# Halved first loads, a weight's low part on VectorE, cross values by transfers and a ternary step on GpSimd, in a decoder layer

## What was changed

The first loads of the input and of the query weight go in two transfers each, and the first query multiplies half by half. The gate weight's low part is computed on VectorE, and VectorE and ScalarE take some operations in another order. Four transfers within SBUF replace the selection products, the loads behind them on that queue now wait for `vx` instead of `o1`, and the wait for `vbd` goes from the first transposes to the first probabilities times values. The first ternary step runs on GpSimd, in four quarters of two operations each.

```diff
-            load(xT_in[0][:, :, :], xt[0], "xT0_in")
+            for kc in range(KC):
+                load(xT_in[0][:, kc, :], xt[0, :, kc, :], ("xT0_in", "xT0_in1")[kc])
...
-            load(pick[:, :, :].rearrange("p a b -> p (a b)"), c_pick, "pick_in")
-            eng.wait_ge(S["o1"], 1)
+            done(eng, "vx_sb", 0)
+            for s in range(2):
+                for h in range(2):
+                    load(vx_by_row[h * SEQ:(h + 1) * SEQ, s, :], vx[s * SEQ:(s + 1) * SEQ, :], "vd")
             load(w2_raw.rearrange("p (k n) -> p k n", k=FC), w2.rearrange(chunks, k=FC), "w2_in")
...
             def first_query():
-                landed(eng, "xT0_in")
-                landed(eng, "qw_in")
-                for oc in range(KC):
-                    mm = split_product(big[:, WQ, oc, :],
-                                       [(qk_raw[:, WQ, kc, oc * P:(oc + 1) * P], xT_in[0][:, kc, :]) for kc in range(KC)])
+                for kc in range(KC):
+                    landed(eng, ("xT0_in", "xT0_in1")[kc])
+                    landed(eng, ("qw_in", "qw_in1")[kc])
+                    for oc in range(KC):
+                        mm = eng.matmul(big[:, WQ, oc, :], qk_raw[:, WQ, kc, oc * P:(oc + 1) * P], xT_in[0][:, kc, :],
+                                        start=(kc == 0 and oc == 0), stop=(kc == KC - 1 and oc == KC - 1))
...
-            def value_spread():
-                landed(eng, "pick_in")
-                done(eng, "vx_sb", 0)
-                done(eng, "x1Tl", 0)
-                for s in range(2):
-                    mm = eng.matmul(spread_bank[:, s, :], pick[:, s, :], vx[:, :], start=True, stop=True)
-                mm.then_inc(S["vd"], 1)
...
                 elif r == 0:
-                    eng.wait_ge(S["vbd"], 2)
+                    done(eng, "x1Tl", 0)
...
                     if i == 0:
                         done(eng, "kx_sb", 1)
+                        eng.wait_ge(S["vbd"], 2)
...
             def cross_values_spread(h):
-                done(eng, "vd", 0)
+                eng.wait_ge(S["vd"], 64)
...
-                src = spread_bank[rows, :, :]...
+                src = vx_by_row[rows, :, :]...
...
-            eng.dma_start(qk_raw[:, WQ, :, :], ...).then_inc(S["qw_in"], 16)
+            for kc in range(KC):
+                eng.dma_start(qk_raw[:, WQ, kc, :], wqk[WQ, :, kc * D:(kc + 1) * D])\
+                   .then_inc(S[("qw_in", "qw_in1")[kc]], 16)
...                                              # ScalarE's list
-            query_parities(1)
             cross_key_high()
             value_parities(1)
             input_high("cT", 0)
+            query_parities(1)
...                                              # VectorE's list
             value_weight_low()
+            gate_weight_low()                    # was the first subtraction on GpSimd's list
+            swap_pairs(1, 1)
+            sine_term(1, 1)
             swap_pairs(1, 0)
-            sine_term(1, 0)
-            swap_pairs(1, 1)
-            query_sum(1)
-            sine_term(1, 1)
-            gate_product(0)
             decayed(0, 0)
             decayed(0, 1)
+            sine_term(1, 0)
+            query_sum(1)
+            gate_product(0)
...
             softmax_shift(0, 1, 1)
-            ternary(0, 0)
             normalize(0, 0)
...
             softmax_shift(1, 0, 1)
-            ternary(0, 1)
             normalize(0, 1)
...                                              # GpSimd
+            def first_ternary(part):
+                width = F * D // (4 * P)
+                cols = slice(part * width, (part + 1) * width)
+                o = w1q[:, :, :].rearrange("p a b -> p (a b)")[:, cols]
+                eng.wait_ge(S["w_thr"], 1)
+                eng.tensor_scalar(w1_raw[:, cols], w1_raw[:, cols], thr[:, 0:1], None, ALU.is_ge)\
+                   .then_inc(S["w_large"], 1)
+                eng.wait_ge(S["w_large"], part + 1)
+                eng.tensor_tensor(o, w1_raw[:, cols], o, ALU.mult).then_inc(S["w_quant1"], 1)
...
             plus_bias(1, 1)
+            first_ternary(0)
+            first_ternary(1)
+            first_ternary(2)
+            first_ternary(3)
             plus_bias(0, 2)
```

More of the change, by code:

```diff
@@ L82, in shape_constants @@
     centre = np.eye(P, dtype=f) - head_mean
-    pick = np.zeros((P, 2, P), f)
-    for s in range(2):
-        pick[:, s] = (b[:, None] == s) & (t[:, None] == t[None, :])
     ones = np.zeros((P, 2, 32), f)
@@ L91, in shape_constants @@
     return {"c_ident": np.eye(P, dtype=f), "c_xpos": xpos.reshape(P, -1), "c_decay": decay.reshape(P, -1),
-            "c_small": small, "c_pick": pick.reshape(P, -1), "c_ones": ones.reshape(P, -1),
+            "c_small": small, "c_ones": ones.reshape(P, -1),
             "c_mean": head_mean, "c_centre": centre}
 def build(nc, x, xt, ct, wqk, wvt, wg, wo, gnw, gnb, xwq, xwkv, xwfc, xbfc, w1, b1, w2, b2,
-          c_ident, c_xpos, c_decay, c_small, c_pick, c_ones, c_mean, c_centre, out):
+          c_ident, c_xpos, c_decay, c_small, c_ones, c_mean, c_centre, out):
     x_blocks = x.rearrange("n p (t c) -> n p t c", t=TP)
@@ L126, in build @@
         head_mean, centre = sb("head_mean", [P, P]), sb("centre", [P, P])
-        pick = sb("pick", [P, 2, P])
         ones = sb("ones", [P, 2, 32])
@@ L156, in build @@
         vx = sb("vx", [P, NB * TP * XG * XD])
+        vx_by_row = sb("vx_by_row", [P, 2, NB * TP * XG * XD])
         vx_bd = sb("vx_bd", [P, 2, NB, TP, XG, 2, 32])
@@ L190, in build @@
         turn_bank, mix_bank, row_bank = banks[0], banks[1][1], banks[1][0]
[L191 to L195, removed]
+        key_bank, value_bank = [row_bank, mix_bank], big[:, 2, 0, :]
+        names = """ident_in x0_in x1_in xT0_in xT0_in1 xT1_in qw_in qw_in1 kw_in xpos_in small_in v_in g_in decay_in c0_in c1_in mean_in xq_in
+            kv_in  wo_in gn_in ones_in wfc_in b1_in w1_in w2_in bias_in centre_in x_store
+            w_hi w_lo w_glo w_late w_zero x_zero w_gn w_abs w_abs_all w_thr w_large w_sign w_quant1 w_quant2 vc wv_hi wv_lo
             xTh xTl q k q_swap k_swap q_terms k_terms q_rot k_rot q_par g th gp v v_par r rm av sqd yg gate_wd gate_bd
@@ L527, in feed_forward @@
                 if u == 0:
-                    eng.wait_ge(S["w_quant1"], 2)
+                    eng.wait_ge(S["w_quant1"], 4)
                 if n == 0:
@@ L584, in _ @@
             cross_queries(0)
-            value_spread()
             cross_scores(0, 0)
@@ L643, in query_key_high @@
                 landed(eng, ("qw_in", "kw_in")[w])
+                if w == WQ:
+                    landed(eng, "qw_in1")
                 copy(w_hi[:, w, :, :], qk_raw[:, w, :, :]).then_inc(S["w_hi"], 1)
@@ L662, in input_high @@
                 landed(eng, f"xT{n}_in" if step == "xT" else f"c{n}_in")
+                if (step, n) == ("xT", 0):
+                    landed(eng, "xT0_in1")
                 o, a = (T_hi, xT_in) if step == "xT" else (cT_hi, cT_in)
@@ L740, in cross_values_spread @@
             def cross_values_spread(h):
-                done(eng, "vd", 0)
+                eng.wait_ge(S["vd"], 64)
                 eng.wait_ge(S["x_zero"], 1)
                 rows = slice(h * SEQ, (h + 1) * SEQ)
-                src = spread_bank[rows, :, :].rearrange("p s c -> p (s c)").rearrange("p (a d) -> p a d", d=XD)
+                src = vx_by_row[rows, :, :].rearrange("p s c -> p (s c)").rearrange("p (a d) -> p a d", d=XD)
                 for jj in range(2):
@@ L794, in gelu_high @@
                 copy(h_hi[:, 2 * u:2 * u + 2, :], h_sb[0][u]).then_inc(S["hh"], 1)
-            eng.dma_start(qk_raw[:, WQ, :, :], wqk[WQ].rearrange("p (k n) -> p k n", k=KC)).then_inc(S["qw_in"], 16)
+            for kc in range(KC):
+                eng.dma_start(qk_raw[:, WQ, kc, :], wqk[WQ, :, kc * D:(kc + 1) * D])\
+                   .then_inc(S[("qw_in", "qw_in1")[kc]], 16)
             eng.preload_act_table_set("exp_and_others")
@@ L885, in query_key_low, with gate_weight_low @@
                    .then_inc(S["w_lo"], 1)
+            def gate_weight_low():
+                eng.wait_ge(S["w_hi"], 3)
+                eng.tensor_tensor(w_lo[:, WG, :, :], g_raw[:, :, :], w_hi[:, WG, :, :], ALU.subtract)\
+                   .then_inc(S["w_glo"], 1)
             def input_low(step, n):
@@ L1023, in thresholds, with second_ternary @@
                 eng.tensor_scalar(thr[:, k:k + 1], row_bank[:, 0, k:k + 1], 0.7, None, ALU.mult).then_inc(S["w_thr"], 1)
-            def ternary(k, half):
-                raw, o = ((w1_raw, w1q), (w2_raw, w2q))[k]
+            def second_ternary(half):
+                raw, o = w2_raw, w2q
                 o = o[:, :, :].rearrange("p a b -> p (a b)")
                 part = slice(half * F * D // (2 * P), (half + 1) * F * D // (2 * P))
-                eng.wait_ge(S["w_thr"], k + 1)
-                eng.scalar_tensor_tensor(out=o[:, part], in0=raw[:, part], scalar=thr[:, k:k + 1], in1=o[:, part],
```

(9 more changed lines are left out.)

## The computation

```
x = layernorm(x + retention(x))        # 16 heads of 16; gate silu(x @ W_G); rotary (xpos) queries and keys
x = layernorm(x + cross_attn(x, ctx))  # 32 query heads of 8 in 8 groups of keys and values, softmax over 64
x = layernorm(x + ffn(x))              # 256 -> 1024 -> 256, exact gelu

def absmean_quant(w):                  # both feed-forward weights
    scale = jnp.mean(jnp.abs(w))
    mask = (jnp.abs(w) >= scale * 0.7).astype(w.dtype)
    return jnp.sign(w) * mask
```

## Where the time went without the edit

| | |
|---|---|
| time, median of 3 runs | 102.66 us (102.42 to 103.14) |
| the profiled execution: time, span of its slowest core | 103.28 us, 101.3 us |
| TensorE, weight loads, VectorE, ScalarE, GpSimd busy | 80%, 69%, 76%, 59%, 30% |
| chain that ended last, by engine | TensorE 51%, VectorE 24%, issue 7%, ScalarE 7%, DMA 6%, GpSimd 2% |
| DMA in the first four slices of 2.53 us | 34, 237, 215, 308 GB/s |
| issue to landing, first query weight (256 KB) | 5.7 us |
| first use of the first ternary weight on TensorE | 74.7 us |
| GpSimd's second residual-plus-bias, ahead of its new ternary step | 53.63 us, for 1.43 us |
| issue of the second feed-forward weight's load | 36.26 us |
| ScalarE's copy of the cross values (`vx`) | 38.86 us, for 0.39 us |

### Its profile

The page is one execution under the profiler, slowest core; times in us unless marked ns, Lnnn a source line. Parts: engine busy times, 40 slices in busy tenths (PEclk is TensorE's granted clock), DMA queues, the critical chain, the costliest instruction groups (busy, mean ns, idle before and its releaser), DMA issues.

```text
span 101.3 us, 3094 instructions; the slowest of 8 cores (99.2 to 101.3 us)
## 1 busy us (share of the span) xinstructions
PE 81.2 (80%) x1312; PEld 69.9 (69%) x1312; DVE 76.8 (76%) x130; ACT 60.1 (59%) x108; POOL 30.2 (30%) x38
## 2 busy tenths in 40 slices
PE   0049987999999597799679997999689897999900
PEld 0037977988959495569557956787379797999900
DVE  3922899997669566549999989999890677689871
ACT  5044207399499684679997959742752998266000
POOL 7700442239999200050005000000220076620040
PEclk9999999999999999999999999999999999999999
DMA  2989799940000019800000000000000000000113
GB/s 34 237 215 308 239 266 332 296 180 0 6 0 6 0 19 337 286 7 6 0 0 0 6 0 6 0 0 6 0 0 6 0 0 6 0 0 0 48 56 104
DMA packets 4764, 7.63 MB, mean 75 GB/s; under 512 B 1168, under 2 KB 2704, under 8 KB 4496
## 3 DMA queue, kind: packets, MB, share of 16 engines
q1 hardware_dynamic: 4608, 7.19, 23.5%
q10 hardware_dynamic: 144, 0.26, 0.9%
HBM read 6.92 MB, written 0.52 MB: 74 GB/s over the span
## 4 chain that ended last, share of the span: by engine, by line
PE 51%; DVE 24%; issue 7%; ACT 7%; DMA 6%; POOL 2%; POOLq 1%; DVEq 0%
PE big L276 9%; PE pair L289 8%; PE pair L558 7%; DMA heads_a<-in_wqk 6%; DVE e_max L1002 6%; PE pair L367 4%; DVE heads_a L1013 4%; PE pair L482 4%; PE pair L276 3%; PE pair L432 3%; PE pair L500 3%; PE big L352 3%; PE pair L271 3%; DVE heads_b L906 2%; PE pair L506 2%
## 5 line engine op out<-in xcount | busy, mean ns | idle before, releaser
L762 ACT ACTIVATE heads_b<-pair 128x512 f32<-128x512 f32 x16 | 8.7, 595 | 5.5 <-PE pair L482 5.5
L1002 DVE TENSOR_REDUCE e_max<-big 128x16 f32<-128x1024 f32 x8 | 9.7, 1211 | 1.4 <-PE big L464 1.4
L1013 DVE TENSOR_TENSOR heads_a<-big,e_max 128x1024 f32<-128x1024 f32 x8 | 9.8, 1223 | 0.2
L482 PE MATMUL pair<-ident,heads_a 128*128 128x128 f32 x64 | 8.6, 278 | 0.7 <-issue 0.7
L276 PE MATMUL big<-xT_in,heads_a 128*128 128x256 f32 x8 | 3.8, 650 | 6.6 <-DMA heads_a<-in_wqk 6.6
L558 PE MATMUL pair<-w2q,w_lo 128*128 128x256 f32 x32 | 8.4, 297 | 0.6 <-POOL w_lo L1193 0.6
L1207 POOL TENSOR_TENSOR x<-x_in,b_sb 128x256 f32<-128x256 f32 x4 | 3.3, 833 | 18.5 <-DVE x_in L993 18.5
L482 PEld LDWEIGHTS pair<-ident,heads_a 128*128 128x128 f32 x64 | 7.0, 142 | 2.5 <-issue 2.5
L1207 POOL TENSOR_TENSOR x_b<-x,bfc_sb 128x256 f32<-128x256 f32 x4 | 2.8, 732 | 18.7 <-DMA b_sb<-in_b 10.3
L558 PE MATMUL pair<-w2q,w_hi 128*128 128x256 f32 x32 | 7.9, 282 | 0.0
L276 PEld LDWEIGHTS big<-xT_in,heads_a 128*128 128x128 f32 x8 | 2.5, 330 | 7.1 <-DMA xT_in<-in_xt 6.5
(11 more groups left out here) (143 smaller groups left out, 236.5 us busy)
## 6 DMA issues: line engine op xcount, KB each, us to landing
w_raw<-in_w SPq DMA_DIRECT2D x2, 1024.0 KB, 7.6
xT_in<-in_xt SPq DMA_DIRECT2D x2, 256.0 KB, 6.0
decay<-in_c_decay SPq DMA_DIRECT2D x1, 512.0 KB, 7.8
cT_in<-in_ct SPq DMA_DIRECT2D x2, 256.0 KB, 6.8
x_in<-in_x SPq DMA_DIRECT2D x2, 256.0 KB, 9.3
out<-x_b SPq DMA_DIRECT2D x4, 128.0 KB, 1.7
heads_a<-in_wqk ACTq DMA_DIRECT2D x1, 256.0 KB, 5.7
heads_a<-in_wqk SPq DMA_DIRECT2D x1, 256.0 KB, 5.8
```

The costliest lines, as they stand in the source:

```text
L482: mm = eng.transpose(turn_bank[r % 2][:, q // 2, q % 2 * P:(q % 2 + 1) * P], flat[:, (4 * r + q) * P:(4 * r + q + 1) * P], ident[:, :])
L762: eng.activation(pT[i % 2][:, r, :, :, :].rearrange("p a b c -> p (a b c)"), turn_bank[r % 2].rearrange("p a b -> p (a b)"), ACT.Exp, scal ...
L1002: eng.tensor_reduce(e_max[n][:, heads], score_rows(half), AX.X, ALU.max).then_inc(S["xm"], 1)
L1013: eng.tensor_tensor(e_sb[i % 2][:, heads, :], score_rows(half), bcast(e_max[n][:, heads], 2, SEQ), ALU.subtract).then_inc(S["xd"], 1)
```

## A guess before measuring

The path was taken to run from first loads through TensorE's query product and VectorE's serial list to the value weight's low part. 0.7 + 1.0 - 0.2 + 0.1 + 0.2 = 1.8 us, giving 100.8 us, range 99.6 to 102.3.

## Timing with the edit

Faster: a run takes 1.0% less time than it did.

| | before | after |
|---|---|---|
| time, median (4 runs each) | 102.63 us (102.42 to 103.14) | 101.66 us (101.38 to 101.83) |
| ratio, 95% interval | | 0.9896, 0.9853 to 0.9939 |
| profiled execution: time, span of the slowest core | 103.28, 101.3 us | 101.63, 99.6 us |
| VectorE, GpSimd, TensorE busy | 76.8, 30.2, 81.2 us | 74.6, 40.6, 79.6 us |
| latest first TensorE product of the eight cores | 6.56 us | 4.20 us |

The change gained 1.0 us of the 1.8 us forecast. Core 3 is the slowest core in both profiles. First its timeline after, 0 to 16 us, the stretch of the earlier trace rows: start, us, engine, line, operation, idle before it and releaser.

A forecast was written before the change was run, and what follows sets the result against it.

The forecast's parts named there:

- the new order: VectorE's list, keys first and decay before the second query's terms: should hide the moved subtraction; 0.2 us taken off the gain.
- The loads: First input and query weight: 256 KB less in front is worth about 1 us, less part of one issue; 0.7 us.
- The gate weight's subtraction: Ahead of the values: moving it off GpSimd, where it slowed VectorE's subtraction beside it, takes 1.0 us off VectorE's list.
- the moved 0.7 us: The gate weight's subtraction, back on VectorE after the value weight, at 0.7 us, which the reordered list should hide.
- The ternary step: VectorE loses two steps of 1.27 us, but it had idled for ScalarE and TensorE carries the path; 0.2 us.
- The cross values: Cross attention: removing two float32 products frees TensorE, but the scores still wait for ScalarE's query copy; about 0.1 us.
- The way to the other side: GpSimd's ternary passes slow VectorE's softmax and norms, some 0.5 us on each of six or seven operations, giving 104 us.

## Looking back

### Why the gain was real but little more than half of the forecast

**The main cause is the halved first loads.** By themselves they took the kernel from 102.98 to 102.41 us (ratio 0.994), and with the loads whole and all else of the change kept it took 102.70 us against 102.94 (ratio 0.998), where the full change has 0.990. So they carry 0.6 to 0.9 us of the 1.0, where each of these ratios has an interval of 0.3% to 0.4% either way. They are also the only part seen to gain by itself: the new order alone made the kernel slower (ratio 1.010), and the subtraction on VectorE, the transfers and the ternary step, put on top of the halves in the old order, left it at 0.998, no better than the halves alone. With whole loads the first product begins anywhere from 4.4 to 7.3 us on the eight cores of the four such profiles, with halves between 3.4 and 5.0; the time is that of the slowest core, so the late cores count. The latest first shuffle was at 10.46, 10.47, 11.09 and 11.19 us with whole loads, and at 9.42, 9.62, 9.88, 9.98 and (with the table's load moved) 10.41 with halves. "DMA: Bandwidth & Descriptors" of the Trainium skill, section "Measured (HBM→SBUF, 128 partitions, SWDGE, issued from GpSimd)", advises large transfers of 1 MiB and up for bandwidth; these halves of 128 KB went the other way and won here: the first half of the query weight landed 3.7 us after its issue, the whole weight 5.7, and the first product needs only the first halves. No run here issues its loads from GpSimd, as that section's figures do.

**The loads, counted at 0.7 us: right in size, in part by luck.** The prediction reasoned that 256 KB less in front is worth 1 us less one issue, and took that as passed on whole. The first product came 1.5 us sooner in the mean, but the first shuffle only 0.6: the key weight and the rotary table, behind the halves, now end last. The start gained twice the forecast, and the loads behind took back more than half, which the prediction didn't have. With the table's load put on ScalarE's queue the key weight came 0.6 to 1.1 us later, and the kernel took 102.69 us, a ratio of 0.998. The next bytes in line limit the gain.

**The gate weight's subtraction, counted at 1.0 us off VectorE's list: right at its place, but less than half of it lasted.** From the first shuffle to the value weight's low part VectorE's list ran 6.45 to 6.57 us on cores where it met GpSimd's subtraction and 5.46 to 5.62 where it didn't; before the change five cores met it, after it none. By block 1's decay, on the slowest core, 0.45 us of this 1.0 was left (18.97 us from the first shuffle before, 18.52 after). A VectorE subtraction of 0.68 us whose operands both lie in SBUF began just behind GpSimd's and took 1.67 to 1.78 us: it ended 0.55 us after GpSimd's did, as if it had waited for it. "SBUF — State Buffer" of the Trainium skill, section "Who interferes with whom", states that a VectorE instruction with two SBUF inputs contends with a GpSimd instruction that reads SBUF, and that this contention is an exclusive lock. The trace agrees, with 1.67 to 1.78 us for 0.68.

**The step that failed is the new order.** The prediction said that the new order, keys first and decay ahead of the second query's terms, should hide the moved 0.7 us. It took 0.2 us off the gain because TensorE and ScalarE must also bring the value weight forward, and put the order itself at no cost. With the order alone added to the kernel before, it took 104.03 us against 102.77, a ratio of 1.010. Its gate product comes last, GpSimd multiplies the gate with the norm weight only then, and VectorE waits 1.82 us for it; from block 0's decay to block 1's the cores need 7.9 us, where the late ones had needed 6.5 to 7.1. Nor did the moved subtraction come back as 0.7 us: beside GpSimd's key sum it took 1.39 to 1.58 us on the eight cores. The prediction had looked at the moved subtraction and not at what GpSimd waits for. But the order isn't simply bad: the changed kernel with the old order took 102.48 us (ratio 0.998), so with the subtraction on VectorE the new order pays 0.8%. The traces show how the two hang together. With the new order and the subtraction on GpSimd, VectorE idles 1.4 us ahead of block 0's decay for TensorE's scores, on all eight cores of the three kernels run that way. In the full change, with the subtraction on VectorE's list, it doesn't idle there on any core. As a pair, with the transfers and the ternary step, they came to a ratio of 0.998 on whole loads (interval 0.995 to 1.002), where the prediction had summed 0.8 us for the pair alone. On top of the halves the same parts brought the ratio from 0.994 to 0.990, about 0.4 us.

**The ternary step, counted at 0.2 us: nothing.** From the first cross scores to the first feed-forward product it is 30.63 us before and after, in the mean of the cores. VectorE's 2.5 us of work became idle time ahead of ScalarE's and TensorE's results. GpSimd's eight passes took 1.57 and 1.29 us by turns and ended by 65.0 us, 8 us ahead of their first use.

**The cross values, counted at 0.1 us: right.** From block 0's output product to the first cross scores the mean went from 8.94 to 8.83 us, since the scores still wait for ScalarE's copy.

**The way to the other side, GpSimd slowing the softmax, did not come about.** The maxima and shifts take 1.21 and 1.22 us as before. They read PSUM; by "SBUF — State Buffer" of the Trainium skill, section "Who interferes with whom", such a VectorE instruction, with at most one SBUF input, does not contend with GpSimd, and the trace agrees. VectorE operations of two SBUF inputs did meet GpSimd in the retention. In the change these were the gate weight's own subtraction, at 1.39 us and more, and block 0's product with its norm factor (`y_g<-y_g,y_rstd`), which took 1.27 or 1.28 us on six cores where it had taken 0.69 to 0.94. The first subtraction of the context, in turn, took 0.68 us where it had taken 1.15.

What stays open: no run had the ternary step or the transfers alone, so their share rests on the unchanged stretches of the traces, and none had the subtraction alone. Of the order's 1.0 us, 0.4 is unexplained. The full change was timed in four runs only (ratio 0.985 to 0.994), and its mean first shuffle of 8.73 us is the earliest of four kernels with the same loads, the others having 9.02 to 9.21; so what undoing the subtraction or the order cost, 0.8% each, may be in part scatter of the loads.

### What to carry to other kernels

When the time is that of the slowest of eight cores, look at the latest core at each milestone and not at the mean: shortening the very first transfer mattered because it cut the late starts. Ahead of a reordering, follow each moved operation to the engines that wait for it; an operation put last on one list starts another engine's chain. And two parts of a change can be worth nothing or less without each other, so undo them both singly and together before you put a price on either.

### What the runs showed of the hardware

- A 128 KB load of the rotary table, issued ahead on another engine's queue, went with a later copy of the key weight on SyncE's queue: 8.20 us in the mean of the cores, against 7.07 to 7.6 in the four kernels with the table behind it. A separate queue did not keep the two loads apart.
- Loads of 256 KB let the first product start at 4.4 to 7.3 us by core, loads of 128 KB at 3.4 to 5.0, in the same place of the queues.
- Beside GpSimd's subtraction a VectorE subtraction of two SBUF operands took 1.67 to 1.78 us for 0.68; the 113 VectorE instructions of 512 columns and two SBUF inputs that were stretched beyond 1 us in the nine profiles all began while a GpSimd instruction ran and ended 0.54 to 0.56 us after it, as if held until then; shuffles and products that read PSUM kept their 0.73 and 0.67 us.
